# Transposing attention probabilities by DMA instead of on TensorE

## The diff under test

In the first and the last attention, GpSimd writes the high fp16 half (exponential times reciprocal) to SBUF, and VectorE makes the low half from the same fp32 exponentials. For every two tiles one DMA, issued from SyncE's queue, transposes both halves of both tiles into PT, in 128-column blocks, laid out by head. TensorE waits for it before the value product; its transposes of these tiles, ScalarE's copy and VectorE's subtraction behind them are gone. The weight loads of the next body are issued from the same unrolled program of SyncE. The loops, lags and PSUM banks are as before; the turned queries use one bank in both attentions. The masked scores and the exponentials share a buffer in the first attention, and the last one keeps 2 tiles of exponentials in place of 4.

```diff
-            m.prob = r.take("prob", [P, 4, a.keys], F32)
-            m.PT = r.pair("PT", [P, 2, a.chunks, W4])
+            m.split = r.take("split", [P, 4, 2, a.keys], F16)
+            m.PT = r.take("PT", [P, 2, HG, 2 * a.chunks * P], F16)
             if a is A0:
-                m.masked = r.take("masked", [P, 4, a.keys], F32)
+                m.prob = r.take("prob", [P, 4, a.keys], F32)
                 m.wo = r.pair("wo", [P, 2 * HG, D])
...
+            if a is A3:
+                m.prob = late.take("prob", [P, 2, a.keys], F32)
+                assert late.at <= after_ctx
...
+        landed = [sem("landed%d" % h) for h in range(HG // 2)]
+        landed_before = {A0: 0, A3: 4 * G}
...
+        def turn_probabilities(sp, a, m, s, w, last_loads):
+
+
+            def slot(i, n, first, units, tail):
+                if units and not tail and n == 6:
+                    sp.wait_ge(m.s.cv_lo, 8 * (i + 1) + 4)
+                    sp.dma_start(m.stage, output_weights(w, i + 1)).then_inc(m.s.ld_w, 16)
+                if units and not tail and n == 16 and i + 2 < G:
+                    sp.wait_ge(m.s.cv_lo, 8 * (i + 1) + 8)
+                    sp.dma_start(m.stage, query_weights(w, i + 2)).then_inc(m.s.ld_w, 16)
+                if not first and not units and not tail and n == 2:
+                    last_loads()
+                prev = None if (first and n < 2) or (tail and n >= 2) else a.back(i, n - 2, units, tail)
+                if prev and prev[1] == "tile":
+                    j, _, k = prev
+                    g, h = divmod(k, HG)
+                    sp.wait_ge(s.probs_lo, 16 * j + k + 1)
+                    if h == 1 and 4 * j + g >= 2:
+                        sp.wait_ge(s.valued, 4 * j + g - 1)
+                    if h % 2:
+                        sp.dma_start_transpose(
+                            m.PT[:, g % 2, h - 1:h + 1].rearrange("p h (c k) -> p (h c) k", k=P),
+                            m.split[:, h - 1:h + 1].rearrange("p h x k -> p (h x k)")).then_inc(landed[h // 2], 16)
+
+            for i in range(a.bodies):
+                for n in range(a.n):
+                    slot(i, n, i == 0, i < a.bodies - 1, False)
+            for n in range(2):
+                slot(a.bodies, n, False, False, True)
...
-                    if kind == "tile":
-                        pe.wait_ge(s.normed, 16 * j + k + 1)
-                        for c in range(a.chunks):
-                            last = pe.transpose(PSflat[:, bank * 512 + c * P:bank * 512 + (c + 1) * P],
-                                                s.prob[:, k % 4, c * P:(c + 1) * P], ident)
-                        last.then_inc(s.turned, 1)
-                    else:
+                    if kind == "unit":
+                        pe.wait_ge(m.s.un_lo, NT * (j + 1) + k)
...
-                PT = [x[:, g % 2] for x in m.PT]
+                PT = m.PT[:, g % 2].rearrange("p h (x c k) -> p h x c k", x=2, k=P)
                 if step <= 3:
                     if step == 1:
-                        pe.wait_ge(s.probs_hi, 16 * j + HG * g + HG)
+                        for h in range(HG // 2):
+                            pe.wait_ge(landed[h], 16 * (landed_before[a] + count))
                         if not (isinstance(j, int) and j == 0 and g == 0):
                             pe.wait_ge(s.o_lo, count - 1)
-                    if step == 3:
-                        pe.wait_ge(s.probs_lo, 16 * j + HG * g + HG)
                     for c in range(a.chunks):
                         last = pe.matmul(PS[:, BANK_O, :], m.V[step == 2][:, tile_of(b, c), bass.ds(j * P, P)],
-                                         PT[step == 3][:, c, :], start=step == 1 and c == 0,
+                                         PT[:, :, int(step == 3), c, :], start=step == 1 and c == 0,
                                          stop=step == 3 and c == a.chunks - 1)
...
-                    if not (first and k < 4):
+                    if a is A2 and not (first and k < 4):
                         act.wait_ge(s.turned, 16 * i + k - 3)
+                    if a is A3 and not (first and k < 2):
+                        act.wait_ge(s.probs_lo, 16 * i + k - 1)
                     bank = scores_bank(a, n)
-                    src = m.masked[:, k % 4, :] if a is A0 else PSflat[:, bank * 512:bank * 512 + a.keys]
-                    act.activation(s.prob[:, k % 4, :], src, ACT.Exp, bias=peak[:, k % 4:k % 4 + 1], scale=scale,
+                    dst = s.prob[:, prob_ring(a, k), :]
+                    src = dst if a is A0 else PSflat[:, bank * 512:bank * 512 + a.keys]
+                    act.activation(dst, src, ACT.Exp, bias=peak[:, k % 4:k % 4 + 1], scale=scale,
...
+                        g, h = divmod(k, HG)
+                        if a is not A2 and not (isinstance(j, int) and j == 0 and g == 0):
+                            pool.wait_ge(landed[h // 2], 16 * (landed_before[a] + 4 * j + g))
 
                         col = slice(k % 4, k % 4 + 1)
                         pool.tensor_tensor(tinyp[:, col], inv[:, col], inv[:, col], ALU.add)
-                        pool.tensor_scalar(s.prob[:, k % 4, :], s.prob[:, k % 4, :], inv[:, k % 4:k % 4 + 1], 1.0,
-                                           ALU.mult, ALU.mult).then_inc(s.normed, 1)
+                        if a is A2:
+                            pool.tensor_scalar(s.prob[:, k % 4, :], s.prob[:, k % 4, :], inv[:, k % 4:k % 4 + 1], 1.0,
+                                               ALU.mult, ALU.mult).then_inc(s.normed, 1)
+                        else:
+                            pool.tensor_scalar(m.split[:, h, 0, :], s.prob[:, prob_ring(a, k), :], inv[:, k % 4:k % 4 + 1],
+                                               1.0, ALU.mult, ALU.mult).then_inc(s.probs_hi, 1)
...
-                            dve.wait_ge(s.exped, 16 * i + k - 3)
+                            dve.wait_ge(s.probs_lo, 16 * i + k - 3)
 
                         dve.memset(tiny[:, k % 4:k % 4 + 1], 0.0)
 
-                        dve.tensor_tensor_reduce(m.masked[:, k % 4, :], PS[:, bank, :], negmask[:, k // HG, :], 1.0, BIG,
+                        dve.tensor_tensor_reduce(s.prob[:, k % 4, :], PS[:, bank, :], negmask[:, k // HG, :], 1.0, BIG,
...
+                prev = None if (first and n < 2) or (tail and n >= 2) else a.back(i, n - 2, units, tail)
+                if prev and prev[1] == "tile" and a is not A2:
+                    j, _, k = prev
+                    dve.wait_ge(s.probs_hi, 16 * j + k + 1)
+                    dve.scalar_tensor_tensor(out=m.split[:, k % 4, 1, :], in0=s.prob[:, prob_ring(a, k), :],
+                                             scalar=inv[:, k % 4:k % 4 + 1], in1=m.split[:, k % 4, 0, :],
+                                             op0=ALU.mult, op1=ALU.subtract).then_inc(s.probs_lo, 1)
```

More of the change, by code:

```diff
@@ L133, in __init__ @@
         self.summed = sem(name + "_summed")
-        self.normed = sem(name + "_normed")
-        self.turned = sem(name + "_turned")
+        if name == "x2":
+            self.normed = sem(name + "_normed")
+            self.turned = sem(name + "_turned")
         self.probs_hi = sem(name + "_probs_hi")
@@ L514, in load_attention @@
             sp.wait_ge(s.cv_vlo, NC)
[L515 to L523, removed]
@@ L525, in load_attention, with query_weights @@
-            load(0, True)
-            with sp.Fori(1, G) as g:
-                load(g, False)
+            sp.dma_start(m.stage, query_weights(w, 0)).then_inc(s.ld_w, 16)
+            sp.wait_ge(s.cv_lo, 4)
+            sp.dma_start(m.stage, output_weights(w, 0)).then_inc(s.ld_w, 16)
+            sp.wait_ge(s.cv_lo, 8)
+            sp.dma_start(m.stage, query_weights(w, 1)).then_inc(s.ld_w, 16)
+        def query_weights(w, g):
+            return w["q"].rearrange("(c p) n -> p c n", p=P)[:, :, g * W4:(g + 1) * W4]
@@ new lines, in output_weights @@
+        def output_weights(w, g):
+            return w["o"].rearrange("(h p) n -> p h n", p=P)[:, g * HG:(g + 1) * HG, :]
+        def turn_probabilities(sp, a, m, s, w, last_loads):
[24 more added lines that the diff above has]
+                slot(a.bodies, n, False, False, True)
@@ L535, in rest, with packed_weights @@
                 sp.dma_start(negmask, dram_rows(T["mask"].rearrange("b s k -> (b s) k"))).then_inc(ld_mask, 16)
[L537 to L540, removed]
+            def packed_weights():
+                sp.wait_ge(M0.s.cv_lo, 8 * G)
+                sp.dma_start(packed, dram_rows(T["f0_w"])).then_inc(ld_f0, 16)
+                sp.dma_start(blocks, dram_rows(T["f0_s"])).then_inc(ld_f0, 16)
+            weights0 = {k: T["x0_w" + k] for k in "qkvo"}
+            load_attention(sp, A0, M0, weights0, lambda: None, rest)
+            turn_probabilities(sp, A0, M0, S0, weights0, packed_weights)
             sp.wait_ge(x_done, XD[0])
@@ L566, in used, with base_weights @@
                 sp.wait_ge(f2_down, 2 * NC)
[L568 to L573, removed]
```

(53 more changed lines are left out.)

## What the kernel has to compute

```python
def xattn0(query, key, value, mask, wq, wk, wv, wo):      # first attention; last one is alike
    q = (query @ wq) -> [b, 32 heads, 256, 128];  k, v: 8 heads of 128, each used by 4 query heads
    q, k = rope(q), rope(k)                                # last: rms_norm(q, w), rms_norm(k, w)
    raw = einsum('bhqd,bhkd->bhqk', q, k) / sqrt(128)
    attn = softmax(raw + mask)                             # last: no mask, keys = 512 context + 256 own tokens
    return einsum('bhqk,bhkd->bhqd', attn, v) @ wo

x = x + tanh(g_xattn[0]) * xattn0(layernorm(x), ctx, ctx, mask, ...)   # x [2, 256, 512], ctx [2, 512, 512]
x = x + tanh(g_ffn[0])   * fp4_ffn(layernorm(x))
x = x + tanh(g_xattn[1]) * quantised_product(layernorm(x), ctx)
x = x + tanh(g_ffn[1])   * threshold_experts(layernorm(x))
x = x + tanh(g_xattn[2]) * low_rank_attention(layernorm(x), ctx)
x = x + tanh(g_ffn[2])   * ternary_ffn(layernorm(x))
x = x + tanh(g_xattn[3]) * xattn3(layernorm(x), ctx, ...)
x = x + tanh(g_ffn[3])   * top2_experts(layernorm(x))
```

## Where the time went without the edit

| | |
|---|---|
| timed runs | 1649.38, 1650.74, 1651.5 us (median 1650.74) |
| profiled execution, its span | 1650.4 us |
| TensorE busy / VectorE / ScalarE / GpSimd | 1471.4 / 1051.5 / 854.2 / 633.2 us |
| L760, probability transposes, three attentions, x1536 | 223.9 us busy, 275 ns each (they overlap) |
| L1163, ScalarE high half, x320 | 217.9 us, 681 ns each |
| L1648, VectorE low half, x320 | 253.4 us, 792 ns each |
| DMA queue q1 | 64.04 MB, 11.9% of 16 engines' span |

### Its profile

One profiled execution on the slowest core, in us unless ns is written; L12 is line 12 of the kernel. 1 busy time (PEld: TensorE's weight loads), 2 busy tenths in 40 slices (PEclk: granted clock), 3 DMA queues, 4 the chain that ended last, 5 costly groups with the idle time before them and its releaser, 6 DMA issues.

```text
span 1650.4 us, 26869 instructions
## 1 busy us (share of the span) xinstructions
PE 1471.4 (89%) x8458; PEld 828.1 (50%) x8458; DVE 1051.5 (64%) x2138; ACT 854.2 (52%) x1951; POOL 633.2 (38%) x967
## 2 busy tenths in 40 slices
PE   4988999999999665687788989899999999999978
PEld 2444555555555323345554444455555555555544
DVE  4444667776767686688987333366666566666655
ACT  3222566665665342556665444466665566665531
POOL 2322554554554330034424322254454445444300
PEclk9999999999999876889999999999999999999989
DMA  6000110101100123100011000010001000100030
GB/s 243 26 26 1 52 52 26 51 28 48 51 25 14 60 46 141 64 1 1 1 67 63 25 26 0 0 52 27 26 25 51 25 25 25 51 25 30 1 58 27
DMA packets 44144, 65.44 MB, mean 40 GB/s; under 512 B 16249, under 2 KB 17913, under 8 KB 43570
## 3 DMA queue, kind: packets, MB, share of 16 engines
q1 hardware_dynamic: 42594, 64.04, 11.9%
q10 hardware_dynamic: 1488, 0.59, 0.1%
HBM read 63.58 MB, written 1.05 MB: 39 GB/s over the span
## 4 chain that ended last, share of the span: by engine, by line
PE 75%; DVE 13%; ACT 5%; issue 4%; POOL 2%; DMA 1%; DVEq 0%; ACTq 0%; POOLq 0%
PE PS L591 13%; PE PS L592 12%; PE PS L593 12%; PE PS L802 12%; PE PS L760 9%; PE PS L817 7%; DVE arena L1648 3%; PE PS L823 2%; PE PS L608 2%; PE PS L766 2%; ACT arena L1163 1%; POOL arena L1328 1%; PE PS L639 1%; DVE arena L1629 1%; PE PS L927 1%
## 5 line engine op out<-in xcount | busy, mean ns | idle before, releaser
L591 PE MATMUL PS<-arena 128*128 128x512 f16 (+6 forms) x1164 | 432.0, 373 | 37.4 <-DVE arena L1779 15.6
L592 PE MATMUL PS<-arena 128*128 128x512 f16 (+6 forms) x1164 | 432.2, 373 | 0.0
L593 PE MATMUL PS<-arena 128*128 128x512 f16 (+6 forms) x1164 | 431.8, 373 | 0.0
L1163 ACT ACTIVATE arena<-PS 128x512 f16<-128x512 f32 (+1 forms) x320 | 217.9, 681 | 304.5 <-PE PS L760 304.0
L1648 DVE TENSOR_TENSOR arena<-PS,arena 128x512 f16<-128x512 f32 (+1 forms) x320 | 253.4, 792 | 127.5 <-ACT arena L1163 126.5
L1399 POOL TENSOR_SCALAR arena<-arena 128x512 f32<-128x512 f32 (+1 forms) x320 | 249.7, 780 | 0.1
L802 PE MATMUL PS<-arena 128*128 128x512 f16 x960 | 237.7, 379 | 0.0
L760 PE MATMUL PS<-arena 128*128 128x128 f32 x1536 | 223.9, 275 | 12.1 <-DVE arena L1648 9.6
L760 PEld LDWEIGHTS PS<-arena 128*128 128x128 f32 x1536 | 183.7, 142 | 65.2 <-DVE arena L1648 21.6
L1328 POOL TENSOR_TENSOR arena<-arena 128x512 f16<-128x512 f32 (+2 forms) x144 | 177.1, 1241 | 77.1 <-ACT arena L1088 41.7
L591 PEld LDWEIGHTS PS<-arena 128*128 128x128 f16 (+3 forms) x1164 | 116.2, 100 | 173.7 <-issue 45.7
(11 more groups left out here) (198 smaller groups left out, 1788.3 us busy)
## 6 DMA issues: line engine op xcount, KB each, us to landing
arena<-x_wq SPq DMA_DIRECT2D x16, 1024.0 KB, 5.4
arena<-x_wo SPq DMA_DIRECT2D x16, 1024.0 KB, 5.4
arena<-ctx SPq DMA_DIRECT2D x2, 2048.0 KB, 10.4
arena<-x_wk SPq DMA_DIRECT2D x2, 2048.0 KB, 12.6
arena<-x_wv SPq DMA_DIRECT2D x2, 2048.0 KB, 17.5
arena<-f_up SPq DMA_DIRECT2D x1, 4096.0 KB, 13.8
arena<-f_down SPq DMA_DIRECT2D x1, 4096.0 KB, 24.2
arena<-f_base SPq DMA_DIRECT2D x2, 1024.0 KB, 5.2
```

Source lines behind the costliest of these rows:

```text
L591: pe.matmul(ps, lh, rh, start=first, stop=False)
L592: pe.matmul(ps, lh, rl, start=False, stop=False)
L593: return pe.matmul(ps, ll, rh, start=False, stop=last)
L1163: act.activation(PT[0][:, g % 2, :, h * P:(h + 1) * P], PSflat[:, bank * 512:bank * 512 + a.keys].rearrange("p (c k) -> p c k", k=P), ACT. ...
```

## Timing with the edit

Run time went up by 6.6%.

The changed kernel takes 1758.74 us (1757.87 to 1759.81), the kernel before 1650.45 us in the same comparison: ratio 1.0657, 95% interval 1.0642 to 1.0672. It is 108 us slower, where 48 us faster was forecast, and it lies above the stated range.

What follows compares the result with a forecast made beforehand. The prediction took TensorE to bound both changed stages: 140 us of transposes saved less 92 us of stalls for the transfers gives 48 us gained, so 1603 us, range 1550 to 1715.

Steps and rivals of the forecast that it cites:

- TensorE bounds both stages: First and last attention: TensorE busy 49.6 and 49.9 of 50 us, at full granted clock.
- 140 us of transposes: Probability transposes taken off TensorE: 56 us in the first attention, 84 us in the last.
- The transfer lands in about 4.2 and 5.2 us: Assumed landing of the added transposing transfers: 512 KB in the first attention, 768 KB in the last.
- The allowance above the plain loads: Transposing transfers taken as 4.2 and 5.2 us, where plain loads take 3.7 and about 4.5.
- Slack of some 2 to 4 us a group: TensorE work left between a group's second transfer and its value products, least where no query projection lies between.
- 92 us of waits: TensorE stalls over 8 bodies: 4.7 us each in the first attention, 6.7 in the last; 38 + 54 us.
- Net 140 - 92 = 48 us gained: Whole kernel: transposes saved on TensorE less stalls for the transfers, 48 us faster.
- The strongest other side: Transfers at half rate land in about 6 and 8 us, weight loads delay them; about 1710 us; slower: chance 0.35.

## Looking back

### Why the prediction was wrong

The main cause: each group's transposing transfer takes 4.3 us to land in the first attention and 5.5 us in the last, and the value product that needs it stands too close behind in TensorE's order. TensorE waited 56 times for 64 groups, 137.0 us in all, about as much as the transposes had cost it. These waits also brought half-clock stretches. With the value products put two slots later, the transfers unchanged, the waits fell to 5.3 us and the kernel took 1599.2 us in place of 1758.74.

- **TensorE bounds both stages, and 140 us of transposes leave it.** Right for the kernel before. The 140 us are an estimate from four fp32 transposes in 0.44 us. With the waits mostly covered, TensorE was busy for 1342.4 us against 1471.4 before, 129 us less, and the kernel came out 51 us below the one before.
- **The transfer lands in about 4.2 and 5.2 us.** Nearly right: 4.3 and 5.5 us from issue. The allowance above the plain loads of the kernel before (3.7 us for 512 KB, 4.5 for 768 KB by interpolation) came from no row, so that it fitted is partly luck. With one transfer for each tile, half the size, 3.1 and 3.7 us were measured. So 256 KB more cost 1.2 us and 384 KB more 1.8 us, both about 218 GB/s, on top of roughly 1.9 us, by extrapolation, that do not shrink. The plain loads of the kernel before give 512 KB in 5.4 - 3.7 = 1.7 us, about 310 GB/s. The Trainium skill, "DMA: Bandwidth & Descriptors", section "Latency and other measured facts", has an effective 261 GB/s for a transposing transfer with a non-contiguous middle dimension, and more for a contiguous one; the rate measured here is below both.
- **Slack of some 2 to 4 us a group, so 92 us of waits.** This is the term that was mis-sized: 137.0 us of waits, 64.0 in the first attention where 38 were forecast and 72.9 in the last where 54 were. The landing time less the waits leaves some 2.3 and 3.2 us of cover a group, an estimate, where the forecast waits come to 3.0 and 3.5. In the group at 254 us TensorE had only 1.1 us of other work left when VectorE's last low half, and with it the transfer's input, was ready; no query projection stood between. There GpSimd's high half was ready at 251.19 us, and VectorE, at other passes until then, began the low half only at 252.99; another order of its passes was not tried. The low half was also stretched by GpSimd: over 200 to 500 us it took 940 ns in the mean. With most of GpSimd's subtractions for the weights left out it took 738 ns, and the kernel only 12 us less, so this is the smaller part.
- **Net 140 - 92 = 48 us gained.** Failed also because two prices were left out of the sum. First the clock: after the 3.65 us wait at 254.83 us, TensorE ran four products in 1.89 us that take 1.03 us otherwise, with a granted clock of 0.52 in that stretch, mostly its lower level, 1.2 in place of 2.4 GHz. The mean granted clock fell from 0.951 to 0.921; as (1 - clock) x span that is 80.9 us withheld before and 138.8 after, an estimate of 58 us more, some of which may fall into idle time. With the value products two slots later the clock is 0.945, and the same 7178 matmuls kept TensorE busy for 1342.4 us in place of 1393.4, so covering the waits gave back 51 us. Second, the output projection waited 40.6 us for ScalarE's copy of the value product, against 4.6 before. This wait does not follow from the first one: with the value products put two slots later the output projection still waits 45.0 us for ScalarE. That the transposes which had stood in that slot used to cover it is argued from the order, not tried.
- **The sum, remade:** -140 (transposes) + 137 (value products) + 36 (ScalarE) + about 58 (clock) + 12 (two waits of split products, 7.4 and 7.3 us, which were 0.9 and 1.5 before) = about +103, against +108 measured. TensorE's own times agree: its busy time fell by 78 us, which is the 140 less some 62 for the clock, and its idle time rose by 184. Of the 156 us by which the forecast was off, the mis-sized waits are thus 45; the clock and ScalarE, both put at nothing, are the larger part.
- **The strongest other side: a transfer at half the rate, with the weight loads delaying it, about 1710 us.** The direction came true, the mechanism did not. The transfer was close to the assumed one, and with the weight loads cut to an eighth the kernel took 1760.74 us, no better.

What stays open: with two slots more the kernel is 51 us faster and not 140. TensorE was idle for 251 us in it (its span of 1593.8 us less 1342.4 busy), against 179 in the kernel before; of these 72 us more, 40 are the output projection's wait for ScalarE. What sets that pace was not tried, nor were the smaller buffers of the change by themselves (2 tiles of exponentials in the last attention, one bank for the turned queries). The two-slot shift was not tried on the kernel before; in stretches of its two attentions TensorE waited 1.8 us of 300 and nothing worth listing of 400, so it had little to cover.

### What to carry to other kernels

When work moves from a saturated engine to a DMA, first write down, for each use, how much of that engine's own work lies between the issue and the use, the shortest case apart, and compare it with the landing time; below it, the engine time saved comes back as waits, plus the clock that the waits cost. If the pipeline has room, put the use later before judging the change: here two slots turned +108 us into -51 us. A smaller last transfer is the second handle: halving it gave back 100 us.

### What the runs showed of the hardware that was not expected

A transposing transfer of 512 KB landed in 4.3 us, of 256 KB in 3.1 us, of 768 KB in 5.5 us and of 384 KB in 3.7 us. Twice as many issues from the same queue, at half the size, did not undo the gain of the earlier landing: the kernel took 1658.23 us in place of 1758.74.

A VectorE pass with two inputs in SBUF, 512 columns wide, took 1.64 us where a GpSimd subtraction between SBUF tiles had begun 0.07 us before it. Where it began 0.08 us before one it took 0.73 us, and GpSimd's subtraction took 1.77 us, against 1.27 in the kernel before. The Trainium skill, "SBUF — State Buffer", section "Who interferes with whom", says that a VectorE instruction with two SBUF inputs contends with a GpSimd instruction that reads SBUF; these rows agree. VectorE's pass of the kernel before, with one input in PSUM, took at most 959 ns even at 768 columns.

After a wait of 3.65 us TensorE's granted clock was 0.52 over the next 2.8 us, mostly its lower level, 1.2 GHz: four products took 1.89 us in place of 1.03. Over the span the 56 waits, 2.4 us each in the mean, went with a fall of the mean granted clock from 0.951 to 0.921; with nearly all of them covered it was 0.945, and the same matmuls took 51 us less.
